# Mixer and expert pass of a metaformer kernel: the instructions of four engines in another order, with other offsets between blocks

## The chip, the cores and the metric

The kernel runs on one core of a Trainium2 chip. The metric is the device time of one execution in microseconds (us), a median over several runs. The names of the engines are those of the profile: PE (TensorE; PEld is its weight load), DVE (VectorE), ACT (ScalarE), POOL (GpSimd), SP (SyncE, which here only issues DMAs).

## The reference

The whole is two layers on an image of 256 x 256 pixels with 128 channels (65,536 tokens). The change touches only the second layer, which is the last pass of the kernel:

```python
x = x + _L1_conv_ref(_ln_c(x), ...)      # mixer
    # xn = layernorm(x); u = gelu(xn)
    # u = _grid_mlp(u, 16, 16, W1, b1); u = _grid_mlp(u, 8, 8, W2, b2); u = _grid_mlp(u, 2, 2, W3, b3)
    # return einsum('nhwc,oc->nhwo', u, We) + be
t = t + _L1_ffn_ref(_ln_t(t), router_w, router_b, expert_w, expert_b)
    # router_probs = softmax(x @ router_w + router_b); top_p, top_i = top_k(router_probs, 2), normalised
    # expert_out = einsum('bnd,edc->bnec', x, expert_w) + expert_b     (8 experts)
    # the two chosen experts, weighted by top_p
```

## The kernel before

Four passes run one after the other: `norm_pass`, `attention_pass`, `recurrence_pass` and `mixer_pass`. Only `mixer_pass` (from L1021) is changed. The three grid MLPs are folded into one 256 x 256 matrix `mix` ahead of its loop.

The pass works on 64 blocks (`NM`) of 1,024 tokens, eight tiles (`TILES`) of 128 x 128 each. A block goes through these stages, each of which is one group of instructions on one engine:

- mixer half: statistics of the input `t2` (DVE L1349) and their aggregation `mvc` (DVE L1359), the factors `rsc`, `bsc` (POOL L1171 to L1180), the normalised tile `xc` (ACT L1425), `xw = xc * ln_w` (DVE L1368), `xb = xw + ln_b` (POOL L1222), gelu `ug` (ACT L1418), the folded matrix (PE L1525), `mT` (ACT L1435), the product with `We` (PE L1537), and `t3 = psD + t2e` (DVE L1376), for which POOL has made `t2e = t2 + out_b` (L1205)
- expert half: statistics of `t3` (DVE L1381, aggregation `mve` L1336), factors `rse`, `bse` (POOL), normalised `xe` (ACT L1444), eight transposes (PE L1506), the high part `xh` (ACT L1412) and the low part `xl` (DVE L1341) of a split into two fp32r tiles, the router's logits (PE L1517, L1518), a top-2 selection in 17 small dependent steps on DVE (`route`, L1257 to L1298, `ROUTE` is 17; after nine of them, `GAP`, ACT takes a tanh, L1430), and the experts
- experts: for tile `t` and each half of the eight experts (`half` 0 and 1), `split3` issues three matmuls of 512 columns (PE L75 to L77) into `psE[i]`. Half 0 is weighted and added up by DVE (`combine`, L1324: eight instructions for a pair of tiles), half 1 is weighted by ACT (`scale_pair`, L1399: four instructions for a tile) into `scaled`, and POOL adds the four planes of `scaled` in three steps for each half of the tiles (`sum_half`: L1187, L1190, L1194), the last one into `acc`. SP writes `acc` out.

The order is written out by hand: each engine has a function `body(m, u)`, in which block `m` is in its expert stage while other stages work on blocks `m + 1` to `m + 4`. `pipeline` (L80) unrolls `m` = -4 to 3, runs `m` = 4 to 55 in a loop of four blocks a turn, and unrolls the rest. Each engine takes its instructions strictly in that order; engines wait for each other by counting semaphores (`upto`, `need`, `wait_ge`). PSUM holds one buffer `psC` (transposes, then the folded matrix), one `psD` (router and `We`), and two `psE`; so `mT` of block `m + 3` and the gates of `m + 1` must be done before PE's `We` stage may write `psD`:

```python
if inside(m + 3, NM):
    upto(pe, mT_s, m + 4)
    upto(pe, route_s, m + 2, ROUTE)
    upto(pe, t3_s, m + 3)
```

The steps of `route` are handed out one at a time between other instructions: eight between the eight statistics L1349, and seven or eight between the instructions of `combine(2)`, by `route_next()`.

Of the kernel before, what the change touches and what calls it, by code (L numbers as in the profile page):

```python
# [1020 lines left out]
def mixer_pass(nc, io, t2_d, out_d):  # L1021

    ctx = ExitStack()
    with ctx:
# [109 lines left out]
        def _(sp):  # L1134
# [9 lines left out]
            def body(m, u):  # L1144
# [19 lines left out]
        def _(pool):  # L1164
# [17 lines left out]
            def sum_half(n, v, h, steps):  # L1182

                x, hs, before = scaled[h], slice(h * WID, (h + 1) * WID), n * 2 * SUMS + h * SUMS
                if 0 in steps:
                    pool.wait_ge(scaled_s, n * TILES + (h + 1) * TILES // 2)
                    pool.tensor_tensor(x[:, :, 0:2, :], x[:, :, 0:2, :], x[:, :, 2:4, :], ALU.add).then_inc(sum_s, 1)  # L1187
                if 1 in steps:
                    pool.wait_ge(sum_s, before + 1)
                    pool.tensor_tensor(x[:, :, 0, :], x[:, :, 0, :], x[:, :, 1, :], ALU.add).then_inc(sum_s, 1)  # L1190
                if 2 in steps:
                    pool.wait_ge(sum_s, before + 2)
                    pool.wait_ge(ex_s, n * 4 * TILES + (h + 1) * 2 * TILES)
                    pool.tensor_tensor(acc[v][:, hs, :], acc[v][:, hs, :], x[:, :, 0, :], ALU.add).then_inc(sum_s, 1)  # L1194

            def body(m, u):
                a, b = (u + 1) % 2, u % 2
                if inside(m - 1, NM):
                    sum_half(m - 1, a, 1, (0, 1))
                if inside(m + 4, NM):  # L1200
                    pool.wait_ge(t2_in[u], (m + 4 - u) * 8 + 32)
                    upto(pool, t3_s, m + 3)
                    for h in range(HALVES):
                        hs = slice(h * WID, (h + 1) * WID)
                        last = pool.tensor_tensor(t2e[b][:, hs, :], t2[u][:, hs, :],  # L1205
                                                  out_b[:, h, :].unsqueeze(1).to_broadcast([P, WID, P]), ALU.add)
                    last.then_inc(t2e_s, 1)
                if inside(m - 1, NM):
                    sum_half(m - 1, a, 1, (2,))
                if inside(m + 4, NM):  # L1210
                    factors(m + 4, mvc, mvc_s, TWICE_MUL, TWICE_ADD, nmc, nmc_s, vc, vc_s, rsc[b], rsc_s, bsc[b],
                            bsc_s, xc_s)
                if inside(m + 2, NM):
                    factors(m + 2, mve, mve_s, 1.0, EPS_LN, nme, nme_s, ve, ve_s, rse[b], rse_s, bse[b], mre_s, xe_s)
                    upto(pool, mre_s, m + 3)
                    pool.tensor_tensor(bse[b][:], bse[b][:], one[:], ALU.add).then_inc(bse_s, 1)
                if inside(m, NM):
                    sum_half(m, b, 0, (0, 1, 2))
                if inside(m + 4, NM):
                    upto(pool, xw_s, m + 5)  # L1220
                    upto(pool, ug_s, m + 4)
                    pool.tensor_tensor(xb[:], xw[:], ln_b[:].unsqueeze(1).to_broadcast([P, TILES, P]),  # L1222
                                       ALU.add).then_inc(xb_s, 1)
# [4 lines left out]
        def _(dve):  # L1228
# [29 lines left out]
            def route(m, a, n):  # L1258
# [41 lines left out]

            def body(m, u):
                a, b = (u + 1) % 2, u % 2
                steps = iter(range(ROUTE if inside(m + 1, NM) else 0))

                def route_next():
                    for n in steps:
                        route(m + 1, a, n)
# [305 lines left out]
```

## Time and profile before

| | |
|---|---|
| median of 3 runs | 4024.43 us (4022.95 to 4026.64) |
| the profiled execution | 4025.29 us, its span 4023.5 us |
| the mixer pass in it | from about 2396 us to the end |
| busy over the whole span | PE 88%, DVE 84%, ACT 79%, POOL 76% |
| mean granted clock of PE | 0.961 of full speed over the span, 1.00 in the pass's loop |

The page's fourth part (the chain that ended last) gives 23% of the span to POOL, 12% to "issue" (the engine waited for nothing that the profile shows) and 3% to ACT. Start and length of an instruction are given in microseconds from the start of the span; rows "xN" stand for N instructions in a row.

### The profile page before, as it was taken

To read this page: it belongs to the slowest core of one execution; us is meant where nothing else is said; L and a number is where in the kernel's file an instruction comes from. 1 tells how busy PE (TensorE), PEld (TensorE's weight loads), DVE (VectorE), ACT (ScalarE), POOL (GpSimd) and SP (SyncE) were. 2 spreads that over 40 slices of the span, in tenths; PEclk is the share of its full clock that TensorE was granted. 3 is DMA by queue.
4 is the path that set the end of the run, shared out by engine and by line. 5 is a ranking of instruction groups with operands and counts; after the bars stand their busy time and mean duration, and the time that the engine had idled before them with its cause. 6 is when DMAs were issued, how large, how long until landed. Compare 5 with 4: busy or idle time off the path is not lost. (4 is left out here: it accounts for less than half of the span.)

```text
span 4023.5 us, 115496 instructions
## 1 busy us (share of the span) xinstructions
PE 3523.4 (88%) x29084; PEld 2791.1 (69%) x29084; DVE 3398.4 (84%) x14326; ACT 3197.1 (79%) x10376; POOL 3051.5 (76%) x3979
## 2 busy tenths in 40 slices
PE   5669999999999999999978856888888888888887
PEld 3348888888888888888866645666666666666666
DVE  8869999999999999999979755877777777777786
ACT  7869999999999999999966525777777777777776
POOL 6658888888888888888860005888888888888886
PEclk7779999999999999999989978999999999999999
DMA  8852222222222222222238980111111111111111
GB/s 261 275 179 72 76 70 79 73 74 76 73 77 70 76 73 77 76 70 79 71 133 322 418 316 19 44 48 44 43 43 45 43 43 43 47 46 43 43 40 30
DMA packets 383897, 385.01 MB, mean 96 GB/s; under 512 B 22433, under 2 KB 321441, under 8 KB 379297
## 3 DMA queue, kind: packets, MB, share of 16 engines
q1 hardware_dynamic: 383648, 382.65, 30.0%
q14 instruction: 209, 1.70, 0.1%
q8 instruction: 40, 0.66, 0.1%
HBM read 213.75 MB, written 168.82 MB: 95 GB/s over the span
## 5 line engine op out<-in xcount | busy, mean ns | idle before, releaser
L597 ACT ACTIVATE prob<-score,least 128x256 f32<-128x256 f32 x2048 | 1018.0, 505 | 0.1
L509 DVE CUSTOM_DVE_ANT_0 score<-psS,bias 128x256 f32<-128x256 f32 x2048 | 744.5, 420 | 52.4 <-PE psS L737 48.8
L1399 ACT ACTIVATE scaled<-psE,gate 128x128 f32<-128x128 f32 x2048 | 558.5, 393 | 45.3 <-PE psE L77 26.8
L75 PE MATMUL psE<-ewh,xh_m 128*128 128x512 f32 x1024 | 448.8, 438 | 156.0 <-DVE acc L1324 82.9
L664 PE MATMUL psT<-ident,prob 128*128 128x128 f32 x4096 | 574.9, 273 | 0.5 <-ACT probT L631 0.5
L1425 ACT ACTIVATE xc<-t,bsc,rsc 128x128 f32<-128x128 f32 x512 | 204.1, 481 | 428.5 <-POOL bsc L1180 428.5
L505 DVE COPY probT<-psT 128x512 f32<-128x512 f32 x768 | 518.3, 675 | 1.0 <-PE psT L664 0.9
L664 PEld LDWEIGHTS psT<-ident,prob 128*128 128x128 f32 x4096 | 459.7, 140 | 6.6 <-issue 0.9
L1324 DVE SCALAR_TENSOR_TENSOR acc<-psE,gate,acc 128x128 f32<-128x128 f32 x1536 | 446.6, 342 | 3.0 <-DVE acc L1324 1.5
L76 PE MATMUL psE<-ewl,xh_m 128*128 128x512 f32 x1024 | 405.7, 396 | 0.0
L77 PE MATMUL psE<-ewh,xl_m 128*128 128x512 f32 x1024 | 405.4, 396 | 0.0
L597 ACT ACTIVATION_READ_ACCUMULATOR prob<-score,least 128x1 f32 x2048 | 401.2, 196 | 0.0
L1205 POOL TENSOR_TENSOR t2e<-t,out_b 128x512 f32<-128x512 f32 x128 | 161.6, 1284 | 301.7 <-DVE out_b L1254 296.4
L75 PEld LDWEIGHTS psE<-ewh,xh_m 128*128 128x128 f32 x1024 | 193.1, 189 | 275.8 <-ACT scaled L1399 123.9
L1187 POOL TENSOR_TENSOR scaled<-scaled 128x1024 f32<-128x1024 f32 x128 | 303.4, 2371 | 54.1 <-ACT scaled L1399 54.1
L484 POOL TENSOR_TENSOR qk_l<-qk,qk_h 128x512 fp32r<-128x512 f32 x256 | 327.5, 1279 | 20.5
L696 PE MATMUL psO<-probT,vv 128*32 128x256 f32 x4096 | 275.0, 386 | 1.7 <-ACT ft L612 0.9
L1525 PE MATMUL psC<-mix,ug 128*128 128x256 f32 x1024 | 241.3, 389 | 15.4 <-ACT ug L1418 15.4
L1324 DVE SCALAR_TENSOR_TENSOR acc<-psE,gate,t 128x128 f32<-128x128 f32 x512 | 161.5, 346 | 82.2 <-PE psE L77 82.0
L77 PEld LDWEIGHTS psE<-ewh,xl_m 128*128 128x128 f32 x1024 | 193.0, 188 | 46.9
L1525 PEld LDWEIGHTS psC<-mix,ug 128*128 128x128 f32 x1024 | 192.9, 193 | 40.2 <-issue 13.8
L1537 PE MATMUL psD<-wet,mT 128*128 128x128 f32 x1024 | 133.2, 284 | 99.0 <-ACT mT L1435 99.0
(202 smaller groups left out, 11029.4 us busy)
## 6 DMA issues: line engine op xcount, KB each, us to landing
x<-in_x SPq DMA_DIRECT2D x64, 512.0 KB, 4.5
zt_scratch<-zt SPq DMA_DIRECT2D x64, 512.0 KB, 4.9
zT<-zt_scratch SPq DMA_DIRECT2D x256, 128.0 KB, 2.5
x_t<-in_x SPq DMA_DIRECT2D x256, 128.0 KB, 2.3
t_scratch<-t SPq DMA_DIRECT2D x256, 128.0 KB, 1.8
wx_scratch<-wx SPq DMA_DIRECT2D x64, 512.0 KB, 3.5
t1b<-t_scratch SPq DMA_DIRECT2D x64, 512.0 KB, 10.0
wxb<-wx_scratch SPq DMA_DIRECT2D x32, 1024.0 KB, 14.1
```

What stands on the lines that cost most here:

```text
L75: pe.matmul(out, x_h, w_h, start=True, stop=False)
L76: pe.matmul(out, x_h, w_l, start=False, stop=False)
L77: return pe.matmul(out, x_l, w_h, start=False, stop=True)
L484: pool.tensor_tensor(qk_l[b][:], qk[b][:], qk_h[b][:].bitcast(F32), ALU.subtract).then_inc(qkl_s, 1)
L505: dve.tensor_copy(probT[v][:, n].rearrange("p t q -> p (t q)"), psT[n % 2][:]).then_inc(probT_s, 1)
L509: last = dve.tensor_tensor_reduce(out=score[a][:, t, n, :], in0=psS[n][:, t * COLS:(t + 1) * COLS], in1=bias[:, t, n, :], scale=1.0, scala ...
L597: last = act.activation(prob[v][:, t, n, :], score[v][:, t, n, :], ACT.Exp, bias=least[v][:, t, n:n + 1], scale=-1.0, accum_out=total[v][: ...
L664: last = pe.transpose(psT[n % 2][:, j * COLS + t * P:j * COLS + (t + 1) * P], prob[b][:, t, n, j * P:(j + 1) * P], ident[:])
L1187: pool.tensor_tensor(x[:, :, 0:2, :], x[:, :, 0:2, :], x[:, :, 2:4, :], ALU.add).then_inc(sum_s, 1)
L1324: dve.scalar_tensor_tensor(acc[b][:, t, :], psE[i][:, 0, e * P:(e + 1) * P], gate[b][:, t, e:e + 1], (acc[b] if e else t3[u])[:, t, :], AL ...
L1399: last = act.activation(scaled[t // WID][:, t % WID, e, :], psE[i][:, 1, e * P:(e + 1) * P], ACT.Identity, scale=gate[b][:, t, 4 + e:5 + e])
L1525: last = pe.matmul(psC[:, w // 2, (w % 2) * COLS:(w % 2 + 1) * COLS], ug[a][:, h * WID + w, :], mix[:, h, :], start=h == 0, stop=h == 1)
```

## The change

Every group of instructions becomes a function of its own (`combine`, `stats_c`, `aggr_c`, `weigh`, `resid`, `stats_e`, `aggr_e`, `low`, `route`; `scale`, `high`, `gelu`, `norm_c`, `tanh`, `mixed`, `norm_e`; `experts`, `turn`, `route_mms`, `mix_mms`, `we_mms`; `factors_c`, `factors_e`, `sum_half`, `with_out_b`, `with_ln_b`), and `body` calls them in a new order. The instructions themselves, their number, tiles and buffers stay. `ex_mm` and `sum_s` are split in two semaphores, one for each half of the experts and of the tiles, because the order of the halves on PE and POOL is no longer the order of the counts. `resid` and the statistics after it now serve block `m + 2` and not `m + 3`, `combine` of the last pair runs one body later, and all engines run one body more. The four new bodies stand below in the order POOL, DVE, ACT, PE; the arguments of `experts` are block, its number for the buffers, pair, half, tile of the pair.

```diff
+        ex_mm = [sem(f"ex_mm{h}") for h in range(HALVES)]
+        sum_s = [sem(f"sum_s{h}") for h in range(HALVES)]
...
+            def body(m, u):
+                with_ln_b(m + 3, u + 3)
+                with_out_b(m + 4, u + 4)
+                sum_half(m - 1, u - 1, 1, 1)
+                factors_c(m + 4, u + 4)
+                sum_half(m, u, 0, 0)
+                sum_half(m - 1, u - 1, 1, 2)
+                sum_half(m, u, 0, 1)
+                factors_e(m + 2, u + 2)
+                sum_half(m, u, 0, 2)
+                sum_half(m, u, 1, 0)
...
+            def route(n, u, start, end):
+                if inside(n, NM):
+                    for k in range(start, end):
+                        route_step(n, u % 2, k)
...
+            def body(m, u):
+                combine(m - 1, u - 1, 3)
+                stats_c(m + 4, u + 4)
+                resid(m + 2, u + 2)
+                combine(m, u, 0)
+                aggr_c(m + 4, u + 4)
+                low(m + 1, u + 1)
+                combine(m, u, 1)
+                route(m + 1, u + 1, *(0, GAP))
+                stats_e(m + 2, u + 2)
+                aggr_e(m + 2, u + 2)
+                combine(m, u, 2)
+                route(m + 1, u + 1, *(GAP, 15))
+                weigh(m + 4, u + 4)
+                route(m + 1, u + 1, *(15, ROUTE))
...
+            def body(m, u):
+                scale(m, u, 0, 0)
+                scale(m, u, 0, 1)
+                high(m + 1, u + 1)
+                scale(m, u, 1, 0)
+                gelu(m + 3, u + 3)
+                scale(m, u, 1, 1)
+                norm_c(m + 4, u + 4)
+                scale(m, u, 2, 0)
+                scale(m, u, 2, 1)
+                tanh(m + 1, u + 1)
+                mixed(m + 3, u + 3)
+                scale(m, u, 3, 0)
+                scale(m, u, 3, 1)
+                norm_e(m + 2, u + 2)
...
+            def body(m, u):
+                experts(m, u, 0, 0, 0)
+                experts(m, u, 0, 0, 1)
+                experts(m, u, 0, 1, 0)
+                experts(m, u, 0, 1, 1)
+                turn(m + 1, u + 1)
+                experts(m, u, 1, 1, 0)
+                experts(m, u, 1, 0, 0)
+                experts(m, u, 1, 0, 1)
+                experts(m, u, 1, 1, 1)
+                route_mms(m + 1, u + 1)
+                experts(m, u, 2, 1, 0)
+                experts(m, u, 2, 0, 0)
+                experts(m, u, 2, 0, 1)
+                mix_mms(m + 3, u + 3)
+                experts(m, u, 2, 1, 1)
+                experts(m, u, 3, 0, 0)
+                experts(m, u, 3, 1, 0)
+                experts(m, u, 3, 0, 1)
+                experts(m, u, 3, 1, 1)
+                we_mms(m + 3, u + 3)
```

How the instructions move, in an unrolled block (the loop has the same order). First DVE, around the statistics of the mixer's input, before: `statc` and the router's steps alternate, then `mvc`, then `combine(2)` alternates with the other router's steps.

```order
L1349 BN_STATS statc<-t_1 128x6
L1279 SCALAR_TENSOR_TENSOR logit<-picked,psD 128x64
L1349 BN_STATS statc<-t_1 128x6
L1281 TENSOR_REDUCE psD<-logit 128x8
L1359 BN_AGGR mvc<-statc 128x2 x8
L1324 SCALAR_TENSOR_TENSOR acc<-psE,gate,t_1 128x128
L1284 TENSOR_TENSOR gap<-top,psD 128x8
L1324 SCALAR_TENSOR_TENSOR acc<-psE,gate,t_1 128x128
L1286 TENSOR_TENSOR psD<-logit,psD 128x64
L1324 SCALAR_TENSOR_TENSOR acc<-psE,gate,acc 128x128
L1273 TENSOR_TENSOR psD<-psD,dec 128x64
```

DVE now, from the statistics of the mixer's input to the first router's steps (line numbers of the changed kernel):

```order
L1352 BN_STATS statc<-t_1 128x6 x8
L1381 TENSOR_TENSOR t_3<-psD,t2e 128x1024
L1341 SCALAR_TENSOR_TENSOR acc<-psE,gate,t_1 128x128 x2
L1341 SCALAR_TENSOR_TENSOR acc<-psE,gate,acc 128x128 x6
L1363 BN_AGGR mvc<-statc 128x2 x8
L1408 TENSOR_TENSOR xl_m<-psC,xh_m 128x1024
L1341 SCALAR_TENSOR_TENSOR acc<-psE,gate,t_1 128x128 x2
L1341 SCALAR_TENSOR_TENSOR acc<-psE,gate,acc 128x128 x6
L1287 TENSOR_REDUCE psD<-psD 128x64
L1289 TENSOR_REDUCE top<-psD 128x8
L1291 TENSOR_TENSOR psD<-psD,top 128x64
```

The aggregation `mvc` has moved from behind `xl` and `combine(1)` to a place ahead of both, and the router's steps stand behind one another with nothing between them.

POOL before, from the factors of the mixer's half to `xb` (L1222):

```order
L1180 TENSOR_TENSOR bsc<-nmc,rsc 128x8
L1171 TENSOR_TENSOR nme<-mve,minus_m 128x8
L1174 TENSOR_SCALAR ve<-mve 128x8
L1177 TENSOR_TENSOR rse<-ve,mhalf_m 128x8
L1180 TENSOR_TENSOR bse<-nme,rse 128x8
L1216 TENSOR_TENSOR bse<-bse,one_m 128x8
L1187 TENSOR_TENSOR scaled<-scaled 128x4x256
L1190 TENSOR_TENSOR scaled<-scaled 128x4x128
L1194 TENSOR_TENSOR acc<-acc,scaled 128x512
L1222 TENSOR_TENSOR xb<-xw,ln_b 128x1024
```

POOL now, from the same factors on:

```order
L1182 TENSOR_TENSOR bsc<-nmc,rsc 128x8
L1202 TENSOR_TENSOR scaled<-scaled 128x4x256
L1210 TENSOR_TENSOR acc<-acc,scaled 128x512
L1206 TENSOR_TENSOR scaled<-scaled 128x4x128
L1173 TENSOR_TENSOR nme<-mve,minus_m 128x8
L1176 TENSOR_SCALAR ve<-mve 128x8
L1179 TENSOR_TENSOR rse<-ve,mhalf_m 128x8
L1182 TENSOR_TENSOR bse<-nme,rse 128x8
L1194 TENSOR_TENSOR bse<-bse,one_m 128x8
L1210 TENSOR_TENSOR acc<-acc,scaled 128x512
L1202 TENSOR_TENSOR scaled<-scaled 128x4x256
L1230 TENSOR_TENSOR xb<-xw,ln_b 128x1024
```

The sums of the two halves of the tiles are now cut into single steps and dealt out, so that no step stands right behind the one whose result it takes, and the factors of the expert half come behind two of them.

ACT before, one block from its first pair of experts (L1399) on:

```order
L1399 ACTIVATE scaled<-psE,gate 128x128 x16
L1412 ACTIVATE xh_m<-psC 128x512 x2
L1418 ACTIVATE ug<-xb 128x1024
L1399 ACTIVATE scaled<-psE,gate 128x128 x8
L1425 ACTIVATE xc<-t_1,bsc,rsc 128x128 x8
L1430 ACTIVATE th_m<-gap 128x8
L1435 ACTIVATE mT<-psC 128x512 x2
L1399 ACTIVATE scaled<-psE,gate 128x128 x8
L1444 ACTIVATE xe<-t_3,bse,rse 128x128 x8
```

ACT now:

```order
L1441 ACTIVATE scaled<-psE,gate 128x128 x8
L1453 ACTIVATE xh_m<-psC 128x512 x2
L1441 ACTIVATE scaled<-psE,gate 128x128 x4
L1462 ACTIVATE ug<-xb 128x1024
L1441 ACTIVATE scaled<-psE,gate 128x128 x4
L1470 ACTIVATE xc<-t_1,bsc,rsc 128x128 x8
L1441 ACTIVATE scaled<-psE,gate 128x128 x8
L1478 ACTIVATE th_m<-gap 128x8
L1486 ACTIVATE mT<-psC 128x512 x2
L1441 ACTIVATE scaled<-psE,gate 128x128 x8
L1496 ACTIVATE xe<-t_3,bse,rse 128x128 x8
```

A pair of expert tiles now stands between `xc` and `th_m`, and `xe` stands at the end of the block, behind the last pair.

## Rows read from the trace of the kernel before

**Rows 1.** Loop's stretch, us: busy PE, PEld, DVE, ACT, POOL; PEclk; DMA share, GB/s

```profile
2684.55:3759.59 1075.04, 898.48 (x4578) 708.08 (x4577) 846.33 (x3697) 775.93 (x2377) 881.13 (x793) 1.00 0.15 44
```

**Rows 2.** Who waited for whom from 2700 to 3900 us (total, times, longest)

```profile
ACT xc L1425 <- POOL bsc L1180: 304.6, 49, 6.3
POOL nmc L1171 <- DVE mvc L1359: 142.5, 49, 4.3
...
DVE mve L1336 <- issue: 18.6, 11, 1.9
```

**Rows 3.** The group of instructions L1368 in the loop's stretch (one a block)

```profile
L1368 DVE TENSOR_TENSOR xw<-xc,ln_w 128x1024 f32<-128x1024 f32 x44 | 64.5, 1465 | 0.0
```

**Rows 4.** DVE in order of time, one block in the loop (start, length, instruction)

```profile
3213.88 0.64 DVE L1336 BATCH_NORM_AGGREGATE mve<-state 128x2 f32<-128x6 f32 x8 [0.18 <-DVE state L1381]
...
3218.24 1.23 DVE L1341 TENSOR_TENSOR xl_m<-psC,xh_m 128x1024 fp32r<-128x1024 f32 x1 [1.63 <-ACT xh_m L1412]
...
3221.45 0.28 DVE L1349 BATCH_NORM_STATS2 statc<-t 128x6 f32<-128x128 f32 x1
...
3224.24 0.64 DVE L1359 BATCH_NORM_AGGREGATE mvc<-statc 128x2 f32<-128x6 f32 x8
...
3230.89 0.23 DVE L1295 SCALAR_TENSOR_TENSOR psD<-psD,th_m 128x64 f32<-128x64 f32 x1 [1.74 <-ACT th_m L1430]
3231.26 0.22 DVE L1298 SCALAR_TENSOR_TENSOR gate<-both,psD 128x64 f32<-128x64 f32 x1
3231.40 0.61 DVE L1324 SCALAR_TENSOR_TENSOR acc<-psE,gate,t 128x128 f32<-128x128 f32 x2
...
3233.47 1.47 DVE L1368 TENSOR_TENSOR xw<-xc,ln_w 128x1024 f32<-128x1024 f32 x1
3234.86 1.21 DVE L1376 TENSOR_TENSOR t<-psD,t2e 128x1024 f32<-128x1024 f32 x1
3236.11 1.64 DVE L1381 BATCH_NORM_STATS2 state<-t 128x6 f32<-128x128 f32 x8
3237.93 0.64 DVE L1336 BATCH_NORM_AGGREGATE mve<-state 128x2 f32<-128x6 f32 x8 [0.18 <-DVE state L1381]
```

**Rows 5.** DVE ahead of the first block, two of the router's steps with nothing between

```profile
2471.22 0.23 DVE L1273 TENSOR_TENSOR psD<-psD,dec 128x64 f32<-128x64 f32 x1
2471.49 0.22 DVE L1275 TENSOR_REDUCE first<-psD 128x8 f32<-128x64 f32 x1
```

**Rows 6.** POOL in order of time, the two additions into acc of one block

```profile
3221.11 1.28 POOL L1194 TENSOR_TENSOR acc<-acc,scaled 128x512 f32<-128x512 f32 x1
...
3234.03 2.08 POOL L1194 TENSOR_TENSOR acc<-acc,scaled 128x512 f32<-128x512 f32 x1 [0.17 <-POOL scaled L1190]
```

**Rows 7.** ACT in order of time, the same block

```profile
3217.07 1.14 ACT L1412 ACTIVATE xh_m<-psC 128x512 fp32r<-128x512 f32 x2
...
3227.49 3.19 ACT L1425 ACTIVATE xc<-t,bsc,rsc 128x128 f32<-128x128 f32 x8 [6.27 <-POOL bsc L1180]
...
3231.64 2.14 ACT L1399 ACTIVATE scaled<-psE,gate 128x128 f32<-128x128 f32 x8
```

**Rows 8.** PE in order of time, the same block

```profile
3219.52 0.28 PE L1517 MATMUL psD<-rwhl,xh_m 128*128 128x16 f32 x1
...
3231.99 2.02 PE L1537 MATMUL psD<-wet,mT 128*128 128x128 f32 x16 [1.51 <-ACT mT L1435]
3233.77 0.48 PE L75 MATMUL psE<-ewh,xh_m 128*128 128x512 f32 x1
...
3236.42 0.39 PE L77 MATMUL psE<-ewh,xl_m 128*128 128x512 f32 x1
```

**Rows 9.** First instructions of two unrolled blocks on DVE, and POOL's last addition

```profile
3921.11 0.58 DVE L1324 SCALAR_TENSOR_TENSOR acc<-psE,gate,t 128x128 f32<-128x128 f32 x2
...
3944.99 0.58 DVE L1324 SCALAR_TENSOR_TENSOR acc<-psE,gate,t 128x128 f32<-128x128 f32 x2
...
4017.71 1.26 POOL L1194 TENSOR_TENSOR acc<-acc,scaled 128x512 f32<-128x512 f32 x1
```

More of the change, by code:

```diff
@@ L1196, in body @@
-            def body(m, u):
[L1197 to L1223, printed above, removed]
@@ new lines, in factors_c, with factors_e @@
+            def factors_c(n, u):
+                if inside(n, NM):
+                    factors(n, mvc, mvc_s, TWICE_MUL, TWICE_ADD, nmc, nmc_s, vc, vc_s, rsc[u % 2], rsc_s, bsc[u % 2],
+                            bsc_s, xc_s)
+            def factors_e(n, u):
+                if inside(n, NM):
+                    factors(n, mve, mve_s, 1.0, EPS_LN, nme, nme_s, ve, ve_s, rse[u % 2], rse_s, bse[u % 2], mre_s,
+                            xe_s)
+                    upto(pool, mre_s, n + 1)
+                    pool.tensor_tensor(bse[u % 2][:], bse[u % 2][:], one[:], ALU.add).then_inc(bse_s, 1)
@@ new lines, in with_out_b @@
+            def with_out_b(n, u):
+                if not inside(n, NM):
+                    return
+                q = u % 4
+                pool.wait_ge(t2_in[q], (n - q) * 8 + 32)
+                upto(pool, t3_s, n - 1)
+                for h in range(HALVES):
+                    hs = slice(h * WID, (h + 1) * WID)
+                    last = pool.tensor_tensor(t2e[u % 2][:, hs, :], t2[q][:, hs, :],
+                                              out_b[:, h, :].unsqueeze(1).to_broadcast([P, WID, P]), ALU.add)
+                last.then_inc(t2e_s, 1)
@@ new lines, in norm_e @@
+            def norm_e(n, u):
+                if not inside(n, NM):
+                    return
+                upto(act, bse_s, n + 1)
+                upto(act, xeT_mm, n - 1)
+                for t in range(TILES):
+                    last = act.activation(xe[u % 2][:, t, :], t3[u % 4][:, t, :], ACT.Identity,
+                                          bias=bse[u % 2][:, t:t + 1], scale=rse[u % 2][:, t:t + 1])
+                last.then_inc(xe_s, 1)
+            def body(m, u):
+                scale(m, u, 0, 0)
[12 more added lines that the diff above has]
+                norm_e(m + 2, u + 2)
@@ new lines, in mix_mms @@
+            def mix_mms(n, u):
+                if not inside(n, NM):
+                    return
+                upto(pe, ug_s, n + 1)
+                upto(pe, xl_s, n - 1)
+                for w in range(WID):
+                    for h in range(HALVES):
+                        last = pe.matmul(psC[:, w // 2, (w % 2) * COLS:(w % 2 + 1) * COLS],
+                                         ug[u % 2][:, h * WID + w, :], mix[:, h, :], start=h == 0, stop=h == 1)
+                last.then_inc(mix_mm, 1)
@@ new lines, in we_mms @@
+            def we_mms(n, u):
+                if not inside(n, NM):
+                    return
+                upto(pe, mT_s, n + 1)
+                upto(pe, route_s, n - 1, ROUTE)
+                upto(pe, t3_s, n)
+                for h in range(HALVES):
+                    for w in range(WID):
+                        last = pe.matmul(psD[:, h, w * P:(w + 1) * P], mT[u % 2][:, w, h * P:(h + 1) * P], wet[:],
+                                         start=True, stop=True)
+                last.then_inc(we_mm, 1)
```

392 lines of the change are left out of this document (188 added, 204 removed).

## The prediction

> **What bounds the kernel now.** I read the busy times of the pass's loop first. From 2684.55 to 3759.59 us [rows 1] DVE's `xw` runs 44 times [rows 3], so this is 44 blocks, eleven turns of four, at 1075.04 / 44 = 24.43 us a block. A block keeps POOL busy for 881.13 / 44 = 20.03 us, PE for 20.4 (overlapped matmuls, so rough), DVE for 19.2 and ACT for 17.6. No engine is full; the block is longer than its busiest engine by some 4 us. PE's granted clock is at its upper level there (1.00).
>
> Next the waits [rows 2]: in 49 blocks ACT waited 304.6 us for `bsc` (6.2 a block), and POOL 142.5 us for `mvc` (2.9 a block). The order of time on DVE [rows 4] gives the circle behind them. It is a ring of dependences through DVE, POOL and ACT: `xl` 3218.24, `combine(1)`, the statistics with router steps between them 3221.45, `mvc` 3224.24 and done at 3224.88; POOL makes `bsc`; ACT starts `xc` at 3227.49 after 6.27 us of idling [rows 7]. From there ACT works with hardly a gap through `xc`, `th`, `mT`, a pair of `scaled`, `xe` and two more pairs to the next `xh`, and DVE's next `xl` waits for that `xh`, as it did for 1.63 us [rows 4]. From 3213.88 to 3237.93, `mve` to `mve`, it is 24.05 us. A turn of the loop costs 97.73 - 4 x 24.05 = 1.5 us more; one "issue" wait of 18.6 / 11 = 1.7 us a turn shows it on DVE [rows 2].
>
> **The change part by part.** No instruction is added or removed, so I ask how long the new order needs on each engine, and then what the rings of dependences need. The splitting of the semaphores costs nothing: the counts are other, the waits as many.
>
> *The ring that binds is cut.* `mvc` (`aggr_c`) now stands right behind `combine(0)`, ahead of `xl`, and its statistics ahead of that. So `bsc` and `xc` no longer wait for the same block's `xh`. The 6.2 us of ACT are free to go. What is late next decides.
>
> *DVE's own row* (start to next start, [rows 4]): four combines of 2.07 (3231.40 to 3233.47), 8.28; two aggregations of 0.6, 1.2; `xl` 1.14 (3.21 from 3218.24 to 3221.45, less a combine); `xw` 1.39; `t3` 1.25; statistics of `t3` with the wait of their aggregation 1.82; the other statistics alone 1.56 (eight at (1.64 - 0.28) / 7). Without the router that is 16.6 us. Before, eight router steps lay between statistics and cost 2.79 - 1.56 = 1.23, the other seven hid as well behind `combine(2)` at about 1.0, the last two took 0.51 (3230.89 to 3231.40): 2.8 together. Now each step stands behind the one that it needs. Such a pair takes 0.27 [rows 5], so 15 x 0.27 = 4.0, less 0.3 where the next group starts early, plus 0.51: 4.2. DVE's row grows by 1.4 to 20.8 us, and DVE becomes the engine with least room. The bound from above for a step is 0.37, the one such pair in the loop (3230.89 to 3231.26 [rows 4]); that instruction has a second wait and a second register step ahead of it, the others have one, so I take 0.27.
>
> *POOL's row* stays at 20.03 [rows 1]. In it one `acc` takes 2.08 and the other 1.28 [rows 6]; the long one runs at the same time as DVE's `xw` (3234.03 against 3233.47). `xw` still meets some POOL instruction, so I leave the 0.8 in.
>
> *PE and ACT* stay below: PE under its 20.4, since overlapped matmuls count twice in it, and ACT at 17.6 [rows 1].
>
> *The new ring.* `We` of the next block is now PE's last stage and waits for the last router step (the gates). I follow it round: `We` 1.78 (3231.99 to 3233.77), four expert groups of three matmuls 3.04 (3233.77 to 3236.81) [rows 8], one tile of `scaled` 1.07 (half of 2.14 [rows 7]), `xh` to `xl` 1.17 (3217.07 to 3218.24), `xl` and `combine(1)` 3.21, router 2.3, statistics and aggregation 2.4, `combine(2)` 2.07, router 1.5, `xw` 1.39, last two steps 0.59, hand-overs 0.05 each as from `xl`'s end 3219.47 to 3219.52 [rows 8], with one of 0.25 before `We` : 20.9 us. The ring's router matmuls just hide behind `combine(1)`: `xl` to their end is 1.28 + 1.95.
>
> The path of POOL and ACT, from the last step-one sum over `xb`, `t2e`, the factors, `xc`, four tiles of `scaled` to the same sum in the next block, takes about 11 of POOL's 20.03 us, then 3.19 for `xc` and some 5 for ACT's `scaled`, `th` and `mT` [rows 7]: near 19, which leaves over 1 us.
>
> So DVE 20.8, POOL 20.0 to 20.8, ring 20.9: three nearly equal limits. None can hide the other's hand-overs, so I add 0.3 and take **21.2 us a block**, and 1.7 / 4 = 0.4 for the loop's turn: 21.6 on average. The turn's stall falls on the engine with least room, but the others have theirs at the same time; bounds are 0.4 and, were they paid one after another on three engines, 1.2.
>
> *The sum.* Loop: 52 x (24.43 - 21.6) = 147 us. Eight blocks outside the loop: 23.88 before (3921.11 to 3944.99 [rows 9]), 21.1 now, 8 x 2.8 = 22 us. Start and end: the last two blocks are bounded by the ping-pong of PE, DVE and ACT, which stays; filling gains a little as `mvc` comes earlier; I take 3, between -5 and +8. Together 172. The profiled execution took 4025.3 us, 0.9 above the median of the runs shown; 4025.3 - 172 = 3853, which I give for the median.
>
> **The rivals.**
> - *Long router steps.* If each dependent step costs the 0.37 of [rows 4], DVE's row is 20.8 + 15 x 0.1 = 22.3 in the loop, where the register steps ahead of a wait are, and the average there 22.7: 52 x 1.7 + 8 x 2.8 + 3 = 114 saved, **3911 us**. For it: the one pair in the loop. Against: single ones are hidden in every combine of [rows 4]. Chance 0.15.
> - *Chained steps cost nothing extra.* Then DVE's row is 19.4 as before, the ring 19.5, and POOL binds at 20.0 plus its hand-overs, 20.4, on average 20.8: 52 x 3.6 + 8 x 3.5 + 3 = 218, **3807 us**. Against it: 0.27 [rows 5] stands beside (2.79 - 1.56) / 8 = 0.15 for a step laid between others [rows 4]. The Trainium skill's page "VectorE: DVE Perf Modes", section "The DRAIN you can't avoid", says that a chain of DVE instructions with a semaphore after each takes as long as one without; by that rule this rival holds, and the rows of this trace speak against it. Chance 0.08.
> - *Another wait.* With three limits so close, waits that I call roomy (`scaled` for POOL's sums, `bse` for `xe`) may bind in turn: 23 us a block, 23.4 on average, 52 x 1.0 + 8 x 0.9 + 0 = 60, **3965 us**. For it: every engine is above 90% busy at 21.2. Chance 0.08.
> - *Slower: the way out of `acc`.* `combine(0)` of block m + 1 waits until both halves of block m - 1 are written out. The second sum into `acc` now ends about 15.5 us into a block, 10.4 us ahead of that combine; before it ended at 3222.39 [rows 6], 16 us ahead of 3238.5. If issue and landing took more than 10.4 us, the block would grow by the excess; from about 13.3 us on it is slower than before. At 14.5 us the block is 25.3, 25.7 on average: 52 x 1.3 + 8 x 1.4 = 79 more, **4104 us**. Against it: from the end of the last sum (4018.97 [rows 9]) to the end of the span it is 4.5 us. Chance 0.03.
> - *It does not do what it says*: another ring takes the old one's place at 24 us and the time stays. Chance 0.02.
>
> **How the numbers follow.** My case has 0.64; its own range (20.9 to 22.0 us a block) is 3835 to 3895. The point is its time, 3853 us. The range 3815 to 3925 takes in the long router steps and half of the lower rival and leaves out the rest, 0.17. A measurement of this kernel can tell about 0.2% (8 us) from no change. Faster by more than that: 0.64 + 0.15 + 0.08 + 0.08 = 0.95; within: 0.02; slower: 0.03.
>
> **What would show it.** In the changed profile: ACT's wait for `bsc` down from 6.2 us to under 2 us a block; the aggregation `mvc` no longer waited for by POOL for 2.9 us; DVE's row of nine router steps 2.3 to 2.5 us long (3.3 if the long-step rival holds, 1.5 if the free one does); DVE over 93% busy or in an unbroken chain; PE's `We` waiting for the gates; 21.2 us between equal instructions and 1.7 more once a turn. I am wrong if an engine other than DVE, POOL or the ring's PE shows a wait over 1 us in each block on the path, if the block is over 22 us with router steps of 0.27, or if `combine(0)` waits for the output's DMA.

## The result

| | median (lowest to highest) | against the kernel before |
|---|---|---|
| kernel before | 4025.53 us, 4 runs | |
| changed kernel | 3903.33 us (3894.26 to 3909.74), 4 runs | 0.9694 [0.9671, 0.9717] |

The change saves 122 us. The profiled execution took 3909.74 us with a span of 3908.0 us.

**The old ring is gone.** Who waited for whom in the changed kernel, from 2700 to 3600 us (total, times, longest):

```profile
ACT scaled L1441 <- PE psE L77: 157.7, 84, 7.8
...
PE psE L75 <- DVE acc L1341: 52.9, 47, 4.4
PEld psD L1601 <- DVE gate L1318: 50.9, 39, 1.6
DVE acc L1341 <- issue: 43.3, 10, 4.6
POOL t2e L1221 <- DVE t L1381: 42.9, 17, 4.5
...
ACT xc L1470 <- POOL bsc L1182: 22.9, 29, 2.0
```

ACT's wait for `bsc`, 6.2 us a block in [rows 2], is 22.9 us in some 40 blocks, and a wait of POOL for `mvc` is no longer in this list. Among what stands in their place is a wait of few times and great length: DVE ahead of `acc`, ten times, 4.3 us on average, on nothing that the profile shows. In [rows 2] the like stood ahead of `mve`, 1.7 us each.

**A plain block.** DVE in order of time, from the router's steps to `xw` of the next block:

```profile
3108.60 0.30 DVE L1287 TENSOR_REDUCE psD<-psD 128x64 f32<-128x128 f32 x1
3108.93 0.23 DVE L1289 TENSOR_REDUCE top<-psD 128x8 f32<-128x64 f32 x1
3109.19 0.23 DVE L1291 TENSOR_TENSOR psD<-psD,top 128x64 f32<-128x64 f32 x1
...
3110.84 1.64 DVE L1390 BATCH_NORM_STATS2 state<-t 128x6 f32<-128x128 f32 x8
...
3116.70 1.98 DVE L1371 TENSOR_TENSOR xw<-xc,ln_w 128x1024 f32<-128x1024 f32 x1
...
3138.20 2.11 DVE L1371 TENSOR_TENSOR xw<-xc,ln_w 128x1024 f32<-128x1024 f32 x1
```

Router steps stand 0.26 apart, nine of them take 2.24 us (3108.60 to 3110.84), and the block takes 21.50 us. `xw` takes 1.98 and 2.11 us, and the next instruction starts 1.91 us behind the first of them, where the prediction had 1.39. POOL tells why, in the block that starts with the second `xw` and in one where `xw` is short (its own row stands among POOL's). (In the kernel before, POOL's `acc` of 2.08 us [rows 6] started inside `xw` of 1.47 [rows 4], and most of the price was POOL's.)

```profile
3137.46 0.20 POOL L1182 TENSOR_TENSOR bse<-nme,rse 128x8 f32<-128x8 f32 x1
3137.74 0.20 POOL L1194 TENSOR_TENSOR bse<-bse,one_m 128x8 f32<-128x8 f32 x1
3137.93 1.29 POOL L1210 TENSOR_TENSOR acc<-acc,scaled 128x512 f32<-128x512 f32 x1
...
3324.65 1.22 DVE L1371 TENSOR_TENSOR xw<-xc,ln_w 128x1024 f32<-128x1024 f32 x1
3325.22 0.70 POOL L1182 TENSOR_TENSOR bse<-nme,rse 128x8 f32<-128x8 f32 x1
3326.01 0.20 POOL L1194 TENSOR_TENSOR bse<-bse,one_m 128x8 f32<-128x8 f32 x1
```

At 3137.93 POOL's `acc` starts 0.27 us ahead of `xw`, runs its usual 1.29 us, and `xw` takes 2.11. At 3324.65 `xw` starts first and takes 1.22 us, and it is POOL's small `bse` that is stretched from 0.20 to 0.70, to just behind the end of `xw`. So the two exclude each other and the one that starts later stands. The Trainium skill's page "SBUF — State Buffer", section "Who interferes with whom", says the same: a VectorE instruction with two SBUF inputs contends with a GpSimd instruction that reads SBUF, as its second input comes through a shared read interface; the shared ports are an exclusive lock, and the order of issue decides who blocks. The trace agrees: 2.11 against 1.29 us in one order, 1.22 against 0.70 in the other.

**The turn of the loop.** DVE from the last `xw` of a turn:

```profile
3181.74 1.85 DVE L1371 TENSOR_TENSOR xw<-xc,ln_w 128x1024 f32<-128x1024 f32 x1
3183.52 0.22 DVE L1315 SCALAR_TENSOR_TENSOR psD<-psD,th_m 128x64 f32<-128x64 f32 x1
3183.88 0.22 DVE L1318 SCALAR_TENSOR_TENSOR gate<-both,psD 128x64 f32<-128x64 f32 x1
3188.63 0.61 DVE L1341 SCALAR_TENSOR_TENSOR acc<-psE,gate,t 128x128 f32<-128x128 f32 x2 [4.53 <-issue]
...
3195.54 0.63 DVE L1363 BATCH_NORM_AGGREGATE mvc<-statc 128x2 f32<-128x6 f32 x8
3198.55 1.23 DVE L1408 TENSOR_TENSOR xl_m<-psC,xh_m 128x1024 fp32r<-128x1024 f32 x1 [2.38 <-ACT xh_m L1453]
...
3209.93 1.96 DVE L1371 TENSOR_TENSOR xw<-xc,ln_w 128x1024 f32<-128x1024 f32 x1
```

PE at the same turn, and then the busy times of a plain block and of the stretch behind the stop, with the columns of [rows 1] (the granted clock is the third figure from the right):

```profile
3184.15 2.05 PE L1601 MATMUL psD<-wet,mT 128*128 128x128 f32 x16 [0.90 <-DVE gate L1318]
3190.59 0.80 PE L75 MATMUL psE<-ewh,xh_m 128*128 128x512 f32 x1 [4.38 <-DVE acc L1341]
3191.18 0.63 PE L76 MATMUL psE<-ewl,xh_m 128*128 128x512 f32 x1
...
3195.88 1.36 PE L1567 MATMUL psC<-ident_m,xe 128*128 128x128 f32 x8
```

```profile
3116.70:3138.20 21.50, 20.18 (x106) 16.19 (x105) 20.48 (x86) 17.98 (x55) 19.07 (x19) 1.00 0.16 46
3188.70:3196.00 7.30, 5.41 (x13) 4.15 (x14) 7.30 (x32) 0.71 (x3) 2.86 (x3) 0.57 0.01 3
```

From `xw` to `xw` it is 28.19 us. DVE stands 4.53 us; PE waits for its `acc` 4.38 us, and comes back at a granted clock of 0.57, near the lower of its two levels (1.2 GHz), with 0.63 us for a matmul that takes 0.40 otherwise. A group of three then takes 1.28 us instead of 0.70, four groups 2.3 us more, and DVE's next `xl` waits 2.38 us. So one stop of 4.5 costs 28.2 - 21.5 = 6.7 us. Of the 52 blocks from the ninth `xw` to the 61st, the twelve at a turn take 27.5 us on average and the 40 others 21.5.

### The profile page after: what moved, and what is told of

Its sections match the earlier page's. It is cut to its first block and busy times, and to the rows that moved or that the text cites. A ratio compares the mean times of both kernels' runs of the same rounds, so it can differ in the third digit from the quotient of the medians.

```text
span 3908.0 us, 115415 instructions
## 1 busy us (share of the span) xinstructions
PE 3535.3 (90%) x29084; PEld 2817.0 (72%) x29084; DVE 3464.7 (89%) x14326; ACT 3215.1 (82%) x10376; POOL 3015.7 (77%) x3979
## 5 line engine op out<-in xcount | busy, mean ns | idle before, releaser
L1441 ACT ACTIVATE scaled<-psE,gate 128x128 f32<-128x128 f32 x2048 | 590.8, 404 | 263.3 <-PE psE L77 215.0
L75 PE MATMUL psE<-ewh,xh_m 128*128 128x512 f32 x1024 | 458.8, 448 | 76.7 <-DVE acc L1341 73.3
L1341 DVE SCALAR_TENSOR_TENSOR acc<-psE,gate,acc 128x128 f32<-128x128 f32 x1536 | 419.4, 343 | 0.0
L76 PE MATMUL psE<-ewl,xh_m 128*128 128x512 f32 x1024 | 417.1, 407 | 0.0
L77 PE MATMUL psE<-ewh,xl_m 128*128 128x512 f32 x1024 | 416.3, 407 | 0.0
L1589 PEld LDWEIGHTS psC<-mix,ug 128*128 128x128 f32 x1024 | 198.6, 194 | 46.5 <-issue 13.8
L76 PEld LDWEIGHTS psE<-ewl,xh_m 128*128 128x128 f32 x1024 | 200.8, 196 | 33.7
L960 ACT ACTIVATE y<-pre,bn_b 128x256 f32<-128x256 f32 x316 | 145.8, 505 | 90.8 <-DVE pre L894 90.6
```

The source lines that it names most:

```text
L75: pe.matmul(out, x_h, w_h, start=True, stop=False)
L76: pe.matmul(out, x_h, w_l, start=False, stop=False)
L77: return pe.matmul(out, x_l, w_h, start=False, stop=True)
L1341: dve.scalar_tensor_tensor(acc[b][:, t, :], psE[i][:, 0, e * P:(e + 1) * P], gate[b][:, t, e:e + 1], (acc[b] if e else t3[u % 4])[:, t, :] ...
L1441: last = act.activation(scaled[t // WID][:, t % WID, e, :], psE[i][:, 1, e * P:(e + 1) * P], ACT.Identity, scale=gate[u % 2][:, t, 4 + e:5 ...
L1589: last = pe.matmul(psC[:, w // 2, (w % 2) * COLS:(w % 2 + 1) * COLS], ug[u % 2][:, h * WID + w, :], mix[:, h, :], start=h == 0, stop=h == 1)
```

## The experiments

All times are medians of four runs; each ratio is to the kernel before, run on the same chip. The chips differ a little: the kernel before took 4022 to 4027 us on them, and 4025.5 beside the changed kernel. So the ratios are the better measure between experiments, and a difference of a few us between two of them shows nothing.

**1. DVE's loop cut elsewhere** (the body begins at `resid` and ends with eight statistics):

```
-                combine(m - 1, u - 1, 3)
-                stats_c(m + 4, u + 4)
                 resid(m + 2, u + 2)
...
+                combine(m, u, 3)
+                stats_c(m + 5, u + 5)
```

> The changed kernel with DVE's loop cut at another place: the sequence of DVE's instructions stays, but a turn now ends behind combine(3) and the eight statistics of the mixer's input (none but the first of which waits), not behind the last router step. Theory 'cut': in the changed kernel a turn costs some 6.4 us more than four plain blocks, of which 4.5 us are DVE standing still because its branch is reached only when the last router step may go, and 2 us are PE's slow clock after its own stillness. Then DVE's stop falls to about 2 us (before: 1.8 behind the same eight statistics), PE keeps its clock, the excess of a turn is under 3 us, and the kernel is 13 x 4 = 50 us faster than the changed kernel, about 3850 us. Rival: the turn costs what it costs wherever it stands: no change, about 3903 us.

Measured 3874.69 us, 0.9634 [0.9618, 0.965]: 29 us less (24 by the ratios), not the 50 expected. DVE at the turn:

```profile
3168.95 1.63 DVE L1352 BATCH_NORM_STATS2 statc<-t 128x6 f32<-128x128 f32 x8
3172.17 1.23 DVE L1381 TENSOR_TENSOR t<-psD,t2e 128x1024 f32<-128x1024 f32 x1 [1.58 <-issue]
```

The stop is 1.6 to 1.9 us in eleven of the twelve turns (3.38 at the first), as in the kernel before, where eight statistics stood ahead of it as well, and PE's clock is 1.00 over the loop. A block at a turn takes 23.0 to 23.4 us in ten of the twelve, 1.6 over the others. But from the first turn on all of the others are 21.4 to 21.8 with `xw` over 1.9 us, where the changed kernel had some of 20.9. From the ninth to the 61st `xw` this trace is 47 us shorter than the changed kernel's, nearly the 50 expected; outside that stretch it loses: the first `xw` comes 5 us later, which lies ahead of the pass, and the last blocks take 21.4 us for 20.4.

**2. Eight blocks a turn instead of four.**

```
-        FIRST, LAST, LOOP0, LOOP1, U = -4, NM, 4, 56, 4
+        FIRST, LAST, LOOP0, LOOP1, U = -4, NM, 4, 52, 8
```

> The changed kernel with eight blocks a turn and six turns in place of thirteen of four (four more blocks stand outside the loop). If a turn costs 6.4 us over plain blocks, seven turns less give 45 us, and the four blocks that leave the loop and run at 20.5 us in place of 21.7 some 4 us more: about 3853 us. Rival: the excess is no cost of the turn but comes back every few blocks of whatever cause (a clock that falls, a transfer): then six or seven us at most, about 3897 us.

Measured 3864.09 us, 0.9615 [0.9598, 0.9632]: 39 us less (32 by the ratios) with half as many stops: five of 3.2 to 4.9 us in the loop.

**3. POOL's first `acc` ahead of the expert half's factors**, so that it no longer meets `xw`:

```
                 sum_half(m, u, 0, 1)
+                sum_half(m, u, 0, 2)
                 factors_e(m + 2, u + 2)
-                sum_half(m, u, 0, 2)
```

> The changed kernel with one step of POOL moved: the addition of the first half's sum into acc comes ahead of the expert half's factors, not behind them, so that no long POOL instruction with two SBUF inputs is running when DVE's xw starts. Theory 'port': xw takes 1.98 to 2.13 us where that addition began ahead of it and 1.22 where it did not, and it stands in DVE's full row. Then xw is 1.22 in every block, the plain block 20.9 in place of 21.5 to 21.9 us, and the kernel 35 to 40 us faster, about 3865 us. Rival: other limits at 21.5 us hold the block, the time stays within 8 us of 3903 though xw is short.

Measured 3897.01 us, 0.969 [0.9674, 0.9706], against 0.9694 for the changed kernel: no difference is shown, where the theory had 35 to 40 us less. `xw` is 1.22 us in every block, and most plain blocks take 20.7, 21.0 and 20.9 us instead of 21.5, 21.9 and 21.7. So in a block where the two meet, the port costs 0.8 us. But the plain blocks are only 0.5 us shorter on average, as some of the changed kernel's were short already and some here are 21.1 to 21.7, and a turn's block takes 27.3 to 28.4 us (27.8 on average for 27.5; the ones of 26 are gone). In the two traces the stretch from the ninth to the 61st `xw` is 16 us shorter; 6 of these are lost ahead of the pass. Experiment 7 against 1 shows the port's worth in the time: 0.959 against 0.9634, 18 us, net of longer turns.

**4. The kernel before with the `mvc` move alone** (PE, ACT and POOL as before; the router's first eight steps then stand in a chain).

```
-                if inside(m + 1, NM):
-                    upto(dve, xh_s, m + 2)
...
-                combine(1)
...
                         last = dve.bn_aggr(mvc[:, t, :], statc[:, t, :])
...
+                if inside(m + 1, NM):
+                    upto(dve, xh_s, m + 2)
...
+                combine(1)
+                for t in range(TILES):
+                    route_next()
```

> The kernel before with one part of the change alone: the statistics of the mixer's input and mvc stand behind combine(0), ahead of xl; the first eight router steps stand where the statistics were, one behind the other. Theory 'ring': the 24.05 us of the kernel before are the ring xl, combine(1), statistics, mvc, POOL's factors, ACT from xc to xh. Cut there, ACT's wait for bsc falls from 6.2 us to under 3 us a block, the block to 22.0 to 23.3 us, and the kernel is 50 to 120 us faster than the kernel before. Rival: the new order of ACT and POOL is what made the kernel faster; then the block stays over 23.7 us and the time within 20 us of the kernel before.

Measured 4065.04 us, 1.0119 [1.0096, 1.0142]: 1.2% slower, and neither expectation holds. PE in one block, which lies behind a turn (DVE had stood 1.79 us there), and a block later; then DVE in the first of them:

```profile
3180.24 0.80 PE L75 MATMUL psE<-ewh,xh_m 128*128 128x512 f32 x1 [3.37 <-DVE acc L1324]
...
3204.22 0.50 PE L75 MATMUL psE<-ewh,xh_m 128*128 128x512 f32 x1 [2.08 <-DVE acc L1324]
```

```profile
3180.36 1.63 DVE L1343 BATCH_NORM_STATS2 statc<-t 128x6 f32<-128x128 f32 x8
3182.18 0.64 DVE L1350 BATCH_NORM_AGGREGATE mvc<-statc 128x2 f32<-128x6 f32 x8 [0.18 <-DVE statc L1343]
3182.74 1.19 DVE L1354 TENSOR_TENSOR xl_m<-psC,xh_m 128x1024 fp32r<-128x1024 f32 x1
3183.85 0.60 DVE L1324 SCALAR_TENSOR_TENSOR acc<-psE,gate,t 128x128 f32<-128x128 f32 x2
...
3188.20 0.23 DVE L1281 TENSOR_REDUCE psD<-logit 128x8 f32<-128x64 f32 x1
3190.56 0.35 DVE L1324 SCALAR_TENSOR_TENSOR acc<-psE,gate,t 128x128 f32<-128x128 f32 x1 [2.13 <-PE psE L77]
```

The statistics and `mvc` ahead of `xl` put `combine(1)` 2.4 us later. PE stood for its buffers, behind the turn its clock fell (0.50 from 3180.20 to 3183.00, a matmul of 0.80, then 0.63), and `combine(2)` waited 2.13 us for PE. In 900 us POOL, in its old order, waited for `xw`, 180.9 us in 36 times. ACT's wait for `bsc` did fall, to 54.0 us in 27 times, yet the block is 25.0 us on average, 0.6 longer. By itself the move does not pay; which of the other new orders it needs, no run separates.

**5. No loop at all**: in the changed kernel all blocks are written out.

```
-        FIRST, LAST, LOOP0, LOOP1, U = -4, NM, 4, 56, 4
+        FIRST, LAST, LOOP0, LOOP1, U = -4, NM, NM, NM, 4
```

> The changed kernel with no loop: all blocks written out one after the other, nothing else changed. Theory (the turn of the loop is what costs 6.4 us each time): 13 x 6.4 = 83 us go, 3820 us; if without turns the port stays with VectorE (xw 1.22 us, blocks of 20.8 instead of 21.6) up to 42 us more, so 3780 to 3825, and no stop over 1 us before VectorE's acc. Rival (the stops belong to the reading of instructions, wherever they stand): they come as often as before and the time stays within 15 us of 3903.

Measured **3788.94 us, 0.9418 [0.9403, 0.9434]**: 114 us less than with the loop (111 by the ratios), inside the 3780 to 3825 expected. One block of it on DVE, and what POOL does beside its first `xw`:

```profile
3165.45 1.22 DVE L1372 TENSOR_TENSOR xw<-xc,ln_w 128x1024 f32<-128x1024 f32 x1
...
3185.88 1.22 DVE L1372 TENSOR_TENSOR xw<-xc,ln_w 128x1024 f32<-128x1024 f32 x1
```

```profile
3165.73 1.00 POOL L1183 TENSOR_TENSOR bse<-nme,rse 128x8 f32<-128x8 f32 x1
3166.81 0.20 POOL L1195 TENSOR_TENSOR bse<-bse,one_m 128x8 f32<-128x8 f32 x1
```

A block takes 20.48 us on average, most of them 20.45, none of 52 under 20.4 or over 20.8. There is no turn and, on DVE, ACT and POOL, no "issue" stop over 0.3 us; `xw` keeps the port, and POOL pays with `bse` (1.00 us for 0.20). DVE and POOL both work without a gap. In the loop a block with a short `xw` had been 20.9. The last router step stands 0.37 behind the one before it there (3325.78 to 3326.15) and 0.26 here; no run separates the rest of the 0.4 us.

**6. Control: the kernel before with no loop** (the same line changed in it).

> Control: the kernel before with no loop, all blocks written out. Theory (in the kernel before the turn met a place where VectorE had slack and cost 1.8 us at most): 13 x 1.8 = 24 us go, 3999 us, and blocks of 24.0. Rival (the turn always cost 6.4 us and was only spread over the block): 3940 us.

Measured 4000.14 us, 0.9943 [0.9926, 0.9959]: 23 us, as expected. So the new order alone, without turns on either side, is worth 4000.1 - 3788.9 = 211 us, 3.4 us a block (23.88 to 20.48); the loop cost 23 us before and 114 us after.

**7. Experiments 1 and 3 together** (the two diffs, nothing else).

> The two earlier edits together: VectorE's loop cut moved to ahead of resid, and POOL's accumulation ahead of the bias of the expert branch. Theory (turn and port are two costs and add up): turn 1.7 to 1.9 us as with the moved cut alone, xw 1.22 us and plain blocks of 20.9 instead of 21.6, so 3875 - 52 x 0.7 = 3838 us. Rival (the port is lost somewhere else as soon as the turn changes, as POOL's accumulation then meets another of VectorE's two-operand instructions): blocks stay at 21.6 and the time at 3875.

Measured 3855.20 us, 0.959 [0.9574, 0.9606], 17 us above the expected 3838. The port is free (`xw` 1.22, blocks of 20.7 and 20.8), but a turn's block takes 24.9 us on average, not 22.6. DVE's stop is 1.75; the one that now counts is ACT's:

```profile
3155.01 3.19 ACT L1496 ACTIVATE xe<-t,bse,rse 128x128 f32<-128x128 f32 x8
3161.12 2.17 ACT L1441 ACTIVATE scaled<-psE,gate 128x128 f32<-128x128 f32 x8 [2.92 <-issue]
```

Each engine turns its own loop and has its own stop. ACT's was there in experiment 1 too, 2.8 to 3.0 us in eight turns, at only 1.6 us more for the block; with blocks of 20.8 for 21.6 it has less room to hide in. ACT's stop is this long although eight `xe` of 0.4 us each stand ahead of its branch.

**8. As 7, with the router's steps laid between statistics and combines again.**

```
-                route(m + 1, u + 1, *(0, GAP))
-                stats_e(m + 2, u + 2)
+                stats_e(m + 2, u + 2, route_next)
...
-                combine(m, u, 2)
-                route(m + 1, u + 1, *(GAP, 15))
+                combine(m, u, 2, route_next)
```

> The kernel with moved cut and early accumulation, and the router's nine and six steps laid again between the statistics and the combines, so that VectorE's row is 1.4 us shorter per block. Theory (VectorE's row alone sets the block): 60 x 1.4 = 84 us less, 3755 us. Rival (POOL's row of 20.4 us stands right behind it): only 0.45 us per block, some 27 us less, 3811 us, and VectorE then waits for what comes out of POOL.

Measured 3864.95 us, 0.9609 [0.9593, 0.9625]: 10 us slower than 7 by the medians, with runs that just overlap (3861 to 3869, 3848 to 3864), where theory and rival both had it faster. Plain blocks are 20.1 to 21.7 us, with `xw` at 1.2 in most and 2.3 in seven, and DVE's stop at the turn is long although the same eight statistics stand ahead of it as in 1 and 7:

```profile
3076.44 1.64 DVE L1354 BATCH_NORM_STATS2 statc<-t 128x6 f32<-128x128 f32 x8
3081.18 1.23 DVE L1383 TENSOR_TENSOR t<-psD,t2e 128x1024 f32<-128x1024 f32 x1 [3.09 <-ACT xe L1508]
```

It is 3.1 to 3.6 us in ten of twelve turns, 1.9 and 1.6 in the other two. The profile puts nine of these ten to ACT's `xe` of the turn just ended, but each time it had ended 0.5 us or more ahead of `t`, and `resid` has to wait only for the `xe` of a block three earlier. So this is the turn's stop as well.

**9. The same laid steps in the kernel of 5** (no loop, POOL's order as changed; the diff is that of 8):

> Against the kernel with no loop (3789 us, 20.45 us a block): the router's steps laid between the statistics and the combines, VectorE's row 1.4 us shorter. Theory (without the turns two rows are level at 20.45: VectorE's, and POOL's 19.65 with the 0.80 for which its bse stands while xw holds the port; POOL stays at 20.4 or more as it meets two-operand instructions elsewhere): 3785 to 3830 us, POOL without gaps, VectorE with waits of 1 to 2 us a block. Rival (VectorE's row alone set the 20.45, and POOL's row falls to 19.65): 60 x 0.8 = 48 us less, 3741 us.

Measured 3805.37 us, 0.9451 [0.9436, 0.9467], 16 us slower than 5. DVE and POOL:

```profile
3202.01 1.23 DVE L1413 TENSOR_TENSOR xl_m<-psC,xh_m 128x1024 fp32r<-128x1024 f32 x1 [1.20 <-ACT xh_m L1466]
...
3211.62 1.84 DVE L1374 TENSOR_TENSOR xw<-xc,ln_w 128x1024 f32<-128x1024 f32 x1
```

```profile
3211.09 1.28 POOL L1207 TENSOR_TENSOR scaled<-scaled 128x512 f32<-128x512 f32 x1
3212.34 1.18 POOL L1174 TENSOR_TENSOR nme<-mve,minus_m 128x8 f32<-128x8 f32 x1
```

DVE has its 1.4 us and spends them: it waits 1.20 for `xh`, and its earlier `xw` meets POOL's sum (`xw` 1.84), then POOL's `nme` stands behind `xw` (1.18 for 0.20). POOL, 919.31 us busy in 950, sets the block: 20.6 to 20.7 us in most, 20.8 on average. Only ahead of that, before POOL was full, was one block 18.7 us where 5 had 20.4.

**10. The kernel of 9 with POOL's move of 3** (the two diffs together):

> No loop, POOL's accumulation ahead of the expert branch's bias, router's steps laid. Theory (POOL's row with its port waits sets the block, and the early accumulation only moves where it meets VectorE): the same as with the laid steps alone, within 15 us. Rival (the accumulation's place costs POOL 0.8 us a block once VectorE is faster): 3741 us.

Measured 3824.18 us, 0.9498 [0.9482, 0.9514]; blocks mostly of 20.8 to 21.7 us, `xw` at 2.2 to 2.3 in most, and 19 us over the last one, where no difference over 15 us was expected. POOL's order of 5 is the best of these for the port.

**11. `mvc` 3.4 us later, in the kernel of 5.**

```
-                aggr_c(m + 4, u + 4)
                 low(m + 1, u + 1)
                 combine(m, u, 1)
+                aggr_c(m + 4, u + 4)
```

> Against the kernel with no loop: one move taken back on VectorE, the aggregation mvc behind combine(1) and xl instead of ahead of them, 3.4 us later. Theory (POOL's row has no room): POOL stands 3.4 - 2.2 = 1.2 us before nmc, its row of 19.65 becomes 20.85, and a block takes 0.4 us more: 3789 + 60 x 0.4 = 3813 us. Rival A (the 3.5 us between xc's end and xw's start cover it all, and the 0.8 of the port gives way): 3789 us. Rival B (the old ring comes back whole, blocks of 23.9 us as before): 3789 + 60 x 3.4 = 3993 us.

Measured 3853.64 us, 0.9574 [0.9558, 0.959]: 65 us over 5, 1.1 us a block. The direction of the theory (0.4 us a block), not its size:

```profile
3203.76 2.41 POOL L1203 TENSOR_TENSOR scaled<-scaled 128x1024 f32<-128x1024 f32 x1 [0.43 <-ACT scaled L1442]
...
3213.72 0.20 POOL L1174 TENSOR_TENSOR nmc<-mvc,minus_m 128x8 f32<-128x8 f32 x1 [1.48 <-DVE mvc L1364]
```

POOL's own row in 5 is 20.45 less the 0.80 at `bse`, 19.65. With 1.48 and 0.43 it is 21.56, and blocks take 21.56 us on average. The expectation had neither the second wait nor the 0.3 by which `mvc` came later still.

**12. DVE's loop cut between the small router steps and `xw`.**

```
+                weigh(m + 3, u + 3)
+                route(m, u, *(15, ROUTE))
                 combine(m - 1, u - 1, 3)
...
-                weigh(m + 4, u + 4)
-                route(m + 1, u + 1, *(15, ROUTE))
```

> The changed kernel with VectorE's loop cut ahead of xw, so that a turn ends with the six small router steps and begins with xw. In the changed kernel the turn stands behind the gates, after a step that waits for ScalarE's tanh, and VectorE stops 4.6 us; with the cut behind eight statistics it stopped 1.8 us. Theory A (the small or waiting instructions ahead of the branch make the stop long, since it then begins only once they are reached): stops of 4 us or more again, now before xw, 3895 to 3915 us. Theory B (only a branch right behind a wait for another engine is dear): stops of 2 us, 3870 to 3885 us.

Measured 3913.53 us, 0.9725 [0.9709, 0.9742]. The stops are back, ahead of `xw`:

```profile
DVE xw L1371 <- issue: 43.7, 10, 5.0
```

4.4 us each, with no wait for another engine in the 1.5 us ahead of the branch, as theory A had it. Where the profile calls the stop on DVE "issue", it is 1.7 to 1.8 us on average with eight statistics ahead of the branch (kernel before, 1, 4, 7; one stop of 48 was 3.4) and 3.9 to 5.0 us with small steps in a chain there (changed kernel, 2, 3, 12). Experiment 8, with 3.1 to 3.6 us behind eight statistics, does not fit this rule, and neither does ACT behind its eight `xe` in 7.

## Why the prediction was right, and where it was not

The range of 3815 to 3925 us holds the median of 3903; of the 172 us forecast, 122 came. The loop alone missed by 69 us; that it is not more than the 50 in all is in part luck, as the items below show.

- **The ring that binds is cut**: right. The wait for `bsc` is under 2 us a block, POOL's for `mvc` is gone, and in experiment 11 one move taken back brings 1.48 us of it again. Experiments 5 and 6 give the worth of the whole order without a loop, 3.4 us a block. Experiment 4 shows that the `mvc` move alone cuts ACT's wait but not the time.
- **DVE's own row**: right in the router steps (0.26 for 0.27; 2.24 for nine, just below the 2.3 to 2.5 given), wrong in `xw`. The prediction saw that `xw` and POOL meet, and left the 0.8 on POOL's side. In most of the loop the order of the two starts is the other one, and DVE pays: plain blocks of 21.5 for 21.2, 52 x 0.3 = 17 us. Without the port's 0.6 to 0.8 they would have been 20.9, 0.3 below the forecast.
- **The new ring and the 0.3 of hand-overs**: `We` does wait for the gates, but with DVE in an unbroken row of 20.48 in experiment 5 neither added anything: 21.2 was 0.7 too long for a block with the port free and no loop. This error hid part of the others, and that is luck.
- **The loop's turn** is the step that failed most. It was taken over from the kernel before, 1.7 us a turn, with an upper bound of 1.2 x 4 = 4.8. It is 6.0 on average: 4.3 us of stop (3.3 to 4.6), and up to 2.1 more as PE comes back at the lower clock. 12 x (6.0 - 1.7) is 52 us. With the 17 of `xw` this is the miss in the loop: 78 us saved (24.40 to 22.89 a block from the ninth to the 61st `xw`) for 147.
- **Outside the loop**: seven of the eight blocks saved 23.0 us (12.7 in four at the start, 10.3 in three at the end), where 22 was forecast for all. Filling gave 13.8 us and the end took 7.2 back, 6.6 for a forecast of 3. The remaining 7.5 us of the difference between the two profiled spans (115.5) lie ahead of the pass, which the change does not touch; the first `xw` of the other traces comes anywhere from 2423 to 2430 us, so they are put down to chance.
- **The forecast's own tests**: DVE's share over the loop is 839.64 / 950 = 88%, not over 93; in a plain block it is 20.48 of 21.50, 95%. The average block is over 22 us (22.9) with router steps of 0.26, which I had named as a sign that I am wrong: I was, about the turn. No `combine(0)` waited for the output's DMA.
- **The rivals**: *long router steps* named 3911 us, nearest of all to the median, by a mechanism that the trace refutes: the number fits by chance. *Chained steps cost nothing extra* is refuted by the 0.26 and by the 1.7 us between the first blocks of 9 and of 5; the rule of the Trainium skill's page "VectorE: DVE Perf Modes", section "The DRAIN you can't avoid", does not carry over to steps that could lie between other instructions. Yet laying them again wins nothing, since POOL is as full. *Another wait* came true in part: a turn's stop counts on ACT once DVE's is short (experiment 7). Its ground, every engine above 90% busy at 21.2, did not hold for ACT: 17.6 of 21.2 is 83%.

What stays open: what sets the length of a stop at the branch. The profile shows instruction fetches around it (the DMA queues with their packets, MB and share, in 40 us from 3120, well ahead of the turn, and in the 8 us of it from 3182):

```profile
q14 instruction: 3, 0.02, 0.2%
```

```profile
q14 instruction: 4, 0.03, 1.2%
```

The Trainium skill's page "Runtime: NRT & Kernel Launch", section "Instruction fetch mechanics", says that fetching ahead is sequential and that a taken branch to a target not in the window must fetch it before going on. That the stops vanish without a loop agrees. That long instructions ahead of the branch hide part of such a fetch was the reading of experiments 1 and 12, but it is not shown: both times also moved what comes behind the branch, and in experiment 8 DVE's stop is 3.1 to 3.6 us behind the very statistics that had 1.6 to 1.9 ahead of it in 7, where only the order of instructions earlier in the body differs. Open too is what each engine's new order is worth by itself: only the `mvc` move was tried alone, and only in one kernel each way (experiments 4 and 11).

## What to carry to other kernels

A loop's stop read in one kernel is not a constant to carry into another order: on DVE it was 1.6 to 5.4 us here with the same instructions in other orders and cuts. When it lands on the engine with least room, the wait and PE's clock multiply it. Try the cut of each engine's body at more than one place and read the stops of all engines after each, or write the loop out if the program's size allows, which removed them all. Where two engines exclude each other on a port, ask which of them starts first in the new order, since the other one waits until it is done; and before shortening one engine's row, look whether a second one is as full.

## What the runs showed of the hardware that I had not expected

- A stop at a loop's branch of up to 5.4 us on DVE and up to 3.9 us on ACT, and none over 0.3 us on these engines when the loop was written out (experiment 5). Behind eight statistics DVE's was mostly 1.6 to 1.9 us, but 3.1 to 3.6 in experiment 8.
- After 4.4 us of idling PE's granted clock was low (0.57 from 3188.70 to 3196.00), which cost 2.3 us beyond the idle itself over four groups of matmuls.
- A POOL instruction on 128 x 8 values of 0.20 us takes up to 1.18 us when it starts inside DVE's `xw`, and `xw` up to 2.3 us instead of 1.22 when it starts inside one of POOL's sums.
